# Ten matmuls of zeros between five scores of a graph-attention and expert kernel

## The diff under test

After each of the scores with the numbers 11 to 15 (counted from 0) two bf16 matmuls of zeros, 128x128 by 128x512, are issued into the bank that the next transposed score of that bank starts afresh. For the scores 11 to 14 that is the bank of transposed score 3, behind a wait for exponential 0; for score 15 that of transposed score 4, behind a wait for exponential 1. Their results are not read.

```diff
             transposed_scores(1)
             scored = NS_U + 3
 
+            FILLED = {NS_U + 3: len(X_BANK), NS_U + 4: len(X_BANK), NS_U + 5: len(X_BANK),
+                      NS_U + 6: len(X_BANK), NS_U + 7: len(X_BANK) + 1}
+
+            def fill(n, times):
+                pe.wait_ge(exp_done, n - len(X_BANK) + 1)
+                for _ in range(times):
+                    pe.matmul(bank[X_BANK[n % len(X_BANK)]][:], warm[:, 0:P], warm[:], start=True, stop=True)
+
             def transpose_rows():
...
                 while scored < min(n + 1 + LEAD, 2 * n + 2 + NS_U + 3, NU * NS_U):
                     score(scored)
+                    if scored in FILLED:
+                        fill(FILLED[scored], 2)
                     scored += 1
```

## The computation

```python
# x 512x128, adj 512x512, 8 heads of 16, 8 experts of 512 hidden units, top 2
h = layernorm(x)
q = (h @ Wq.T + bq); k = ((h_neigh + E[adj]) @ Wk.T + bk); v = ((h_neigh + E[adj]) @ Wv.T + bv)
scores = einsum('bhd,bnhd->bhn', q, k) / sqrt(16)
scores = where(adj == 0, -1e9, scores)
attn   = where(adj == 0, 0, softmax(scores))
x = x + (attn @ v) @ Wo.T + bo
xn = layernorm(x)
xe = xn * ln_g[e] + ln_b[e]                       # for each expert e
y[e] = gelu(xe @ W1[e] + b1[e]) @ W2[e] + b2[e]
out = x + sum over the two best experts of weight * y[e]
```

## Where the time went without the edit

| what | value |
|---|---|
| median of 3 runs (lowest, highest) | 115.81 us (115.57, 115.81) |
| profiled execution: its time, its span | 116.45 us, 114.6 us |
| tensor engine, matmul, busy | 107.6 us (94%) |
| vector engine busy | 74.9 us (65%) |
| scalar engine busy | 74.1 us (65%) |
| mean granted clock of the tensor engine | 0.985 |
| tensor engine's share of the chain that ended last | 83% |

### Its profile

One profiled execution on the slowest core, in us unless ns is written; L12 is line 12 of the kernel. 1 busy time (PEld: TensorE's weight loads), 2 busy tenths in 40 slices (PEclk: granted clock), 3 DMA queues, 4 the chain that ended last, 5 costly groups with the idle time before them and its releaser, 6 DMA issues.

```text
span 114.6 us, 2414 instructions
## 1 busy us (share of the span) xinstructions
PE 107.6 (94%) x836; PEld 88.4 (77%) x836; DVE 74.9 (65%) x260; ACT 74.1 (65%) x157; POOL 29.1 (25%) x42
## 2 busy tenths in 40 slices
PE   5867999799999999999999999999999999999991
PEld 2434757467666667767799999999899999999991
DVE  5887799884376793258959577959966455662231
ACT  1437999575799588586897576556446565655630
POOL 5438970373041240040235047202000000000000
PEclk9999999976999999999999999999999999999999
DMA  2888893500500230600000000000000100000001
GB/s 45 230 285 215 176 373 137 170 21 23 163 3 0 84 108 0 181 5 6 0 0 0 0 6 3 0 0 0 6 0 3 46 6 0 0 0 0 0 6 46
DMA packets 8953, 6.71 MB, mean 59 GB/s; under 512 B 1046, under 2 KB 7374, under 8 KB 8942
## 3 DMA queue, kind: packets, MB, share of 16 engines
q1 hardware_dynamic: 7838, 5.96, 16.6%
q0 software_dynamic: 160, 0.14, 1.7%
q10 hardware_dynamic: 944, 0.46, 1.4%
HBM read 6.20 MB, written 0.26 MB: 56 GB/s over the span
## 4 chain that ended last, share of the span: by engine, by line
PE 83%; DVE 6%; DMA 3%; ACT 2%; issue 1%; SPq 1%; POOL 1%; DVEq 0%; ACTq 0%
PE bank L582 23%; PE bank L568 8%; PE bank L440 7%; PE bank L570 7%; PE bank L569 7%; PE bank L477 6%; PE bank L480 6%; PE bank L495 6%; DMA cols<-in_L_gnn_E_dram 3%; DVE junk L909 3%; PE bank L419 2%; PE bank L709 2%; PE bank L552 1%; PE bank L380 1%; PE bank L395 1%
## 5 line engine op out<-in xcount | busy, mean ns | idle before, releaser
L817 ACT ACTIVATE PT<-bank,cols 128x256 f32<-128x256 f32 x64 | 30.1, 476 | 19.0 <-PE bank L570 19.0
L582 PE MATMUL bank<-w_sb,PT 128*128 128x128 f32 x240 | 36.5, 275 | 0.0
L582 PEld LDWEIGHTS bank<-w_sb,PT 128*128 128x128 f32 x240 | 31.8, 191 | 0.0
L909 DVE CUSTOM_DVE_ANT_0 junk<-bank,maskb 128x512 bf16<-128x512 f32 x32 | 21.7, 690 | 7.0 <-PE bank L440 6.9
L568 PE MATMUL bank<-xe_part,w_part 128*128 128x256 f32 x64 | 23.3, 364 | 0.0
L768 ACT ACTIVATE PT<-bank 128x512 f32<-128x512 f32 x32 | 18.1, 595 | 4.5 <-PE bank L480 4.0
L1028 DVE SCALAR_TENSOR_TENSOR acc<-bank,wexp,acc 128x128 f32<-128x128 f32 x32 | 9.8, 345 | 14.8 <-PE bank L582 14.0
L480 PE MATMUL bank<-QA,KA 66*128 66x256 f32 x64 | 19.0, 390 | 0.0
L570 PE MATMUL bank<-xe_part,w_part 128*128 128x256 f32 x64 | 18.0, 282 | 0.0
L569 PE MATMUL bank<-xe_part,w_part 128*128 128x256 f32 x64 | 18.0, 282 | 0.0
L322 POOL TENSOR_TENSOR w_part<-w_sb,w_part 128x512 fp32r<-128x512 f32 x8 | 10.3, 1293 | 21.8 <-ACT w_part L776 21.8
(11 more groups left out here) (139 smaller groups left out, 135.4 us busy)
## 6 DMA issues: line engine op xcount, KB each, us to landing
w_sb<-in_L_ffn_W_dram SPq DMA_DIRECT2D x16, 256.0 KB, 5.1
adj_sb<-in_adj_dram SPq DMA_DIRECT2D x2, 512.0 KB, 5.6
hn_sb<-in_L_gnn_h_neigh_dram ACTq DMA_DIRECT2D x1, 256.0 KB, 3.9
x_sb<-in_x_dram SPq DMA_DIRECT2D x1, 128.0 KB, 3.1
x_sb<-in_x_dram ACTq DMA_DIRECT2D x1, 128.0 KB, 4.0
out_dram<-acc SPq DMA_DIRECT2D x1, 128.0 KB, 1.8
out_dram<-acc SPq DMA_DIRECT2D x2, 64.0 KB, 1.5
bv_bc<-in_L_gnn_bv_dram POOLq DMA_DIRECT2D x1, 64.0 KB, 4.1
```

Source lines behind the costliest of these rows:

```text
L582: last = pe.matmul(bank[S_BANK[m % 2]][:, t * P:(t + 1) * P], hid[:, n % NH_RING, t * P:(t + 1) * P], w2_sb[:, e, c, :], start=(c == 0 and ...
L817: act.activation(hid[:, n % NH_RING, :], bank[X_BANK[(NU * NX_U + n) % len(X_BANK)]][:, 0:TOK], ACT.Gelu, bias=cols[:, C_B1 + n % HALF_E:C ...
L909: dve.tensor_tensor_reduce(out=junk[:, n % 2, :], in0=bank[S_BANK[n % 2]][:], in1=maskb[:, unit[u][0] * HT + t, :], scale=1.0, scalar=-3e3 ...
```

## Timing with the edit

Change in run time: +0.53%.

The kernel with the fills took 116.23 us (median of 22 runs, from 115.63), the kernel before, run beside it, 115.58 us (median of 22, from 114.89). The ratio is 1.0053, 95% interval 1.0031 to 1.0075: slower by about 0.6 us. The ratio leaves out, on both sides, executions more than 1.5% above the fastest of the same kernel.

A forecast was written before the change was run, and what follows sets the result against it. The tensor engine was taken to be first short of work, then at half clock, between score 11 and the masks. Fills +0.6, dip -1.5, later maxima +0.1 gave -0.8 us: 115.0 us, range 114.4 to 116.2.

The forecast's parts named there:

- What bounds the stretch: Scores 11 to 16: tensor engine waits on vector and scalar engines, busy 1.66 and 1.48 us, then slows until 28 us.
- The price of the fills: From 20.27 us to the end of score 16: ten matmuls, 2.2 us, 1.6 us in waits, 0.6 us added.
- 0.1 us more behind a maximum: After the fills: the vector engine ends its maxima later, so the transpose of the maxima may wait 0.1 us.
- What the dip costs: From 24.48 us to the masks at 28.61: 4.13 us hold 2.6 us of full-clock work, so 1.5 us come back.
- the forecast of -0.8 us: Whole kernel: net change of +0.6 - 1.5 + 0.1 us, giving 115.0 us.
- That the dip belongs to the kernel's time: Stretch from 24.48 us to the masks: the 1.5 us given back was counted in full in the forecast time.
- The way to the other side: Dip comes all the same or later, 0.6 us or more added, nothing given back: 116.4 us; slower had chance 0.20.

The follow-up runs named there:

- the repeat: The full change, all ten matmuls of 512 columns, run once more beside the kernel before on the same chip: 116.19 us in 12 runs, ratio 1.0031.

## Looking back

### Why the prediction was wrong

**The main cause.** The added matmuls cost about 0.6 us in every execution, and what they are there to prevent happens in few: a dip, a spell between 24 and 28 us in which the tensor engine's granted clock fell to half and the matmul against the mask took up to 0.43 instead of 0.23 us. From the second query projection to the transposes of the masks the tensor engine's chain took 8.05 us with the fills, 7.46 us with the fills cut to 16 columns and no dip of the clock, and 8.78 and 8.76 us in the two profiled executions of before, which both had the dip. Of 56 executions of the unchanged kernel 7 had a mean granted clock of 0.985 (median 116.56 us); the other 49 ran at 0.999 or 1.000 (median 115.45 us). With the fills all 31 executions within 1.5% of the fastest ran at 0.999 or more, with a median of 116.17 us: 0.7 us above the many, 0.4 us below the few. The median of before is one without the dip, so it became slower.

**What bounds the stretch: right.** The prediction said that between the scores 11 and 16 the tensor engine waits for the vector and the scalar engine, and that it then runs at half clock. The trace of before shows both, and with the fills it was busy 1.93 and 2.00 us of the two stretches in question instead of 1.66 and 1.48.

**The price of the fills: nearly right.** The forecast was ten times 0.22 us, of which 1.6 us fall into waits and 0.6 us are left, and 0.1 us more behind a maximum. Measured: 0.59 us in all instead of 0.7. It lands mainly in one place. Without the pair after score 14 the stretch took 7.62 us; that pair, 0.45 us of work, is on the path whole, since it delays score 15 and with it the maximum that the transpose of the maxima waits for. The other eight matmuls together cost 0.16 us. Nothing is lost behind the stretch: from the transposes of the masks to the end of the span all seven traces need 85.9 to 86.2 us. The medians give 0.7 us instead of 0.59. Single executions of either kernel spread by more than 1 us, so the remaining 0.1 us may be scatter; no run isolates it.

**What the dip costs: nearly right.** 1.5 us were expected to come back; 1.32 us did. At full clock the stretch isn't pure tensor work: the transpose of the maxima then waits for the vector engine, in the run with short fills (start us, us, what):

```profile
24.08 0.69 DVE junk L919
24.77 0.02 DVE mx L919
...
25.53 0.38 PE bank L450 x2
```

Between the two profiled executions the forecast of -0.8 us came out as 8.05 - 8.78 = -0.73 us.

**That the dip belongs to the kernel's time: wrong, and this is the step that failed.** The -1.5 us were set against the median, as if the dip stood in each run. In 7 of 56 executions it is worth 1.32 us x 7/56 = 0.17 us on the average, and nothing in the median, against a price of 0.59 us each time. The fills would pay, on the average, only if the dip came in more than 0.59/1.32 = 45% of the executions; by the medians above (0.72 against 1.11 us) in more than 65%. The highest share seen on either chip, with the executions left out counted in, is 9 of 23. The table of before held the warning: the profiled execution took 116.45 us, the three timed runs 115.57, 115.81 and 115.81. The profiled one was longer by 0.64 us than the median, and it lies among the runs with the dip (116.41 to 116.65). The prediction noted only that the trace has a dip, and didn't ask whether the timed runs had one.

**The way to the other side was named with the wrong cause.** It was that the dip comes all the same, with 116.4 us. The size is near, the mechanism isn't: none of the 31 executions with the fills shows it. (Three longer ones, of 119.32 to 121.29 us, had a clock of 0.971 to 0.986; where it fell isn't known, and they don't bear on the median.) If the chance of a dip stayed at 7 in 56, 31 executions without one would happen by luck with a chance of 0.875^31, 1.6%; on the chip of the repeat alone, with 4 of 18, twelve without one with 5%. That the fills prevent it is therefore likely, not certain.

**Why it comes in some executions only** was not isolated. The same program at its start, before any fill, already differs from run to run: the first weight transposes took 0.27 us in both traces with a dip, but 0.42 us in that of the full fills and in that with the short ones, so the clock rose at different moments. In three further traces, with five, eight and ten fills of 512 columns, they also took 0.27 us, and none of these dipped. In the trace with one fill after each score the clock first rose at 4.18 us, between the 3.95 and 4.33 us of the two that dipped: this speaks for the fills as what prevented the dip there, in one trace. Whether the moment of the start decides in the kernel without fills stays open, since no trace of that kernel without a dip was taken. The Trainium skill, "TensorE: Matmul & The Clock Gate", section "What's actually happening", says that the window in which activity is judged is "free-running" and doesn't reset when a kernel starts. By that rule the thin stretch counts only where it falls badly against the window; the spread of starts, and 7 of 56 executions with a dip at the same work, agree with it, but no run here moved the window by itself.

### What to carry to other kernels

A dip of the clock in the profiled execution is an observation of one execution. Before paying for its removal, compare that execution's time with the timed runs and read the clock of as many as are listed; the gain is on the average the dip's cost times its share of the executions, and in the median nothing while that share is well below half; the price of filling is paid each time. If a stretch is to be filled, do it where the engine waits anyway: here eight of ten matmuls cost 0.16 us together, and two that stood ahead of a score which another engine waited for cost 0.43 us.

### What the runs showed of the hardware

The tensor engine's clock may fall or stay with the same program: behind a stretch of 4 us with 3.13 and 3.22 us busy it fell in two traces, in both of which the engine's longest single idle time there was 0.44 us, while 49 of 56 executions of the unchanged kernel stayed at 0.999 or more. In the start the column of the granted clock reads 1.00 from 0 to 8 us in the trace with the fills, though the matmuls of zeros took 0.43 us there until the rise at 7.04 us and 0.22 us later, so the lower level has to be read from durations there.
